# Three unrolled passes over a batch turned into one hardware loop with register-valued semaphore waits

### Which function is being tuned?

```python
x = L0_attn_hidden                               # (4, 512, 256)
x = x + attn(layernorm(x), memory, Wq, Wk, Wv, Wo, log_beta, ...)
x = x + ffn(layernorm(x), ln1_w, ..., sd_w)

# attn: memory attention
K = (layernorm(memory) @ Wk.T) per head;  V = (layernorm(memory) @ Wv.T) per head
for _ in range(3):
    scores = einsum('bhsd,hnd->bhsn', xi, K) * beta
    xi = einsum('bhsn,hnd->bhsd', entmax15(scores), V)
out = xi.reshape(B, S, H * hd) @ Wo.T

# ffn: causal attention, then experts
attn = softmax(causal(q k^T / sqrt(128)));  x = x + (attn v) @ wo
t = rmsnorm(x);  cw = top-6 of softmax(t @ gate_w.T), normalised
out = x + sum_e cw_e * expert_e(t) + shared(t)
```

### What was edited?

The three written-out passes become the body of one hardware loop `nc.Fori(0, 3)`, with b = i + 1 as an expression of the loop's register. Every wait whose threshold holds b now compares with a value that the engine's sequencer works out in registers, on each engine for itself; the slices of `x_all`, `mean` and `scale` and the output's address that hold b become register-valued too. At 17 places an explicit `nop(nofuse=True)` is put behind such a wait, so that the wait isn't carried by the instruction that follows. The steps that get the tokens of the coming b ready (`if coming`) now run in the last pass too, on data that nobody uses. Names of tiles lose their b. The arithmetic of the passes, its order, the tiles' sizes and the DMAs stay.

```diff
 def place(b):
-    return B - 1 if b == 0 else b - 1
+    return B - 1 if isinstance(b, int) and b == 0 else b - 1
...
     dve.wait_ge(step_done, steps.value(i, steps.n))
+    dve.nop(nofuse=True)
     for t in range(lo, hi):
         dve.bn_aggr(m.mv[:, t, :], m.bn[:, t, :]).then_inc(step_done, 1)
...
             def sweep(pair, k, s, i):
                 if i == 0:
                     pool.wait_ge(m.tau_ready, b * (STEPS * 2 * EVALS) + (turn(s, pair) * EVALS + k))
+                    pool.nop(nofuse=True)
...
             def sweep(pair, k, s, i):
                 if i == 0:
                     act.wait_ge(m.tau_ready, b * (STEPS * 2 * EVALS) + (turn(s, pair) * EVALS + k))
+                    act.nop(nofuse=True)
...
                 dve.wait_ge(m.stats_done, stats_n.value(b, stats_n.n))
+                dve.nop(nofuse=True)
...
             def finals(t, s):
                 dve.wait_ge(m.small_done, small_n.value(b, small_n.n))
+                dve.nop(nofuse=True)
                 final(t, s)
...
                     pool.wait_ge(m.rinv_ready, b * (H * TB) + (h * TB + t + 1))
+                    pool.nop(nofuse=True)
...
             for h in range(H):
                 head(b, h)
-            if coming:
-                transpose_inputs(pe, m, ps, ident, b + 1, PAIRS[0], 4)
+            transpose_inputs(pe, m, ps, ident, b + 1, PAIRS[0], 4)
...
             def maximum(b, h, t):
                 dve.wait_ge(m.scores_done, (b * H + h) * TB + (t + 1))
+                dve.nop(nofuse=True)
...
-            if coming:
-                normalise_inputs(dve, m, x_all, stats, b, b + 1)
+            normalise_inputs(dve, m, x_all, stats, 0 if isinstance(b, int) else b, b + 1)
...
         causal_attention(nc, m, io, ps, x_all, stats, consts, 0, "first")
-        for b in range(1, B):
+        with nc.Fori(0, B - 1) as i:
+            b = i + 1
             memory_attention(nc, m, io, out, ps, x_all, fold, stats, consts, b, beside=True)
-            causal_attention(nc, m, io, ps, x_all, stats, consts, b, f"of_{b}")
+            causal_attention(nc, m, io, ps, x_all, stats, consts, b, "rest")
         experts_alone(nc, m, ps, io, out, x_all, stats, consts, B - 1)
```

More of the change, by code:

```diff
@@ L405, in load_first @@
 def load_first(sp, m, b):
-    if b == B:
+    if isinstance(b, int) and b == B:
         return
-    if b > 0:
+    if not (isinstance(b, int) and b == 0):
         sp.wait_ge(m.qk_done, b * (2 * H))
+        sp.nop(nofuse=True)
     load_head(sp, m, 0, m.first_w)
 def load_early(sp, m, b):
-    if b == B:
+    if isinstance(b, int) and b == B:
         return
@@ L523, in __init__ @@
         self.wgu = m.w_parts
[L524 to L527, removed]
+        self.wd = tile(f"wd_{self.lag}", [P, BUFS, D])
+        self.cwB = tile(f"cwB_{self.lag}", [P, BUFS, S])
+        self.act_g = tile(f"act_g_{self.lag}", [P, 2, S])
+        self.hidden = tile(f"hidden_{self.lag}", [P, 2, S])
     def load_weights(self, sp, n):
@@ L832, in memory_attention @@
     with ctx:
-        tile = lambda n, s, d=F32: ctx.enter_context(nc.sbuf_tensor(f"{n}_{beside}_{b}", s, d))
+        tile = lambda n, s, d=F32: ctx.enter_context(nc.sbuf_tensor(f"{n}_{beside}", s, d))
         hT = m.hT
@@ L850, in memory_attention @@
         ident = consts[0]
-        router = Router(nc, ctx, m, ps, io, stats, b - 1, f"beside_{b}") if beside else None
+        router = Router(nc, ctx, m, ps, io, stats, b - 1, "beside") if beside else None
         experts = Experts(nc, ctx, m, ps, io, out, b - 1, ((6, 7), (6, 7))) if beside else None
@@ L1526, in causal_attention @@
         w_head = (m.first_w, m.w_parts[:, DC, :, :, :, :])
-        split = Split(m, io, m.tT, [tile(f"parts_beside{e}", [P, 2, PART], F32R) for e in range(2)]) if b == 0 else None
+        split = Split(m, io, m.tT, [tile(f"parts_beside{e}", [P, 2, PART], F32R) for e in range(2)]) if isinstance(b, int) else None
         hT_hi, hT_lo = m.tT_hi, m.tT_lo
@@ L1546, in split_units @@
             return range(min(GU_FROM + 2 * h, UNITS), min(GU_FROM + 2 * h + 2, UNITS))
-        coming = b + 1 < B
         VALUE_BANKS = (6, 7, 0, 6)
@@ L1639, in transpose_prob @@
                         pe.wait_ge(m.pT_act_saved, g * 2 + 1)
-                        if b > 0 or h > 0:
+                        if not (isinstance(b, int) and h == 0):
                             pe.wait_ge(m.pT_lo_saved, g)
@@ L1694, in _ @@
             attend(b, H - 1)
-            if coming:
-                pe.wait_ge(m.hT_ready, (b + 1) * TB + 2)
-                transpose_inputs(pe, m, ps, ident, b + 1, PAIRS[1], 4)
+            pe.wait_ge(m.hT_ready, (b + 1) * TB + 2)
+            transpose_inputs(pe, m, ps, ident, b + 1, PAIRS[1], 4)
             pe.wait_ge(m.o_saved, b * H + (H + 2))
@@ L1702, in _ @@
                 output(t, range(H))
-            if coming:
-                pe.wait_ge(m.hT_ready, (b + 1) * TB + TB)
+            pe.wait_ge(m.hT_ready, (b + 1) * TB + TB)
             transpose_y(pe, m, ps, ident, b, 0, TB - 1)
@@ L1735, in _ @@
                 head(b, h)
-            if coming:
-                keep_inputs(act, m, ps, stats, b + 1, PAIRS[:1], (4, 4))
+            keep_inputs(act, m, ps, stats, b + 1, PAIRS[:1], (4, 4))
             save_prob(b, H - 1)
             save_o(b, H - 1)
-            if coming:
-                keep_inputs(act, m, ps, stats, b + 1, PAIRS[1:], (4, 4))
+            keep_inputs(act, m, ps, stats, b + 1, PAIRS[1:], (4, 4))
         @block.vector
```

### Where does the old version spend its time?

One profiled execution on the slowest core, in us unless ns is written; L12 is line 12 of the kernel. 1 busy time (PEld: TensorE's weight loads), 2 busy tenths in 40 slices (PEclk: granted clock), 3 DMA queues, 4 the chain that ended last, 5 costly groups with the idle time before them and its releaser, 6 DMA issues. The chain is left out here.

```text
span 2009.0 us, 26494 instructions
## 1 busy us (share of the span) xinstructions
PE 1808.5 (90%) x8514; PEld 1479.4 (74%) x8514; DVE 1353.7 (67%) x4187; ACT 1024.1 (51%) x2449; POOL 615.9 (31%) x1048
## 2 busy tenths in 40 slices
PE   7764589999899999999999999999999989999898
PEld 6553477778777777778777777777777777777787
DVE  5999975444999985443899985543899986453311
ACT  2666645552666654552577653553467753554111
POOL 0445515540344331220234431221243441222022
PEclk9898699999999999999999999999999999999899
DMA  4222217731223313220222233220232221420264
GB/s 134 79 79 94 79 63 258 254 133 51 83 92 99 104 61 115 74 74 27 88 93 92 92 98 103 76 74 11 67 121 92 92 84 54 145 75 22 94 211 150
DMA packets 87096, 195.26 MB, mean 97 GB/s; under 512 B 10352, under 2 KB 37744, under 8 KB 86960
## 3 DMA queue, kind: packets, MB, share of 16 engines
q1 hardware_dynamic: 84272, 191.47, 28.4%
q10 hardware_dynamic: 2688, 2.11, 0.3%
HBM read 165.62 MB, written 27.92 MB: 96 GB/s over the span
## 5 line engine op out<-in xcount | busy, mean ns | idle before, releaser
L586 PE MATMUL bank<-tT_hi,w_parts 128*128 128x512 f32 x800 | 290.8, 424 | 19.1 <-ACT act_g L604 10.2
L1286 DVE BATCH_NORM_STATS2 bn_True<-r_True 128x6 f32<-128x512 f32 x432 | 268.7, 691 | 2.3 <-ACT r_True L1134 2.3
L896 POOL TENSOR_SCALAR r_True<-R_True,tau_True 128x256 f32<-128x256 f32 x432 | 196.7, 475 | 170.9 <-DVE tau_True L1312 170.9
L1134 ACT ACTIVATE r_True<-R_True,neg_tau_True 128x256 f32<-128x256 f32 x432 | 179.4, 498 | 85.1 <-DVE tau_True L1312 85.1
L569 POOL TENSOR_TENSOR act_g<-act_g,cwB 128x512 f32<-128x512 f32 x88 | 111.9, 1271 | 353.0 <-ACT act_g L604 353.0
L1580 POOL TENSOR_SCALAR prob_of<-prob_of,rinv_of 128x128 f32<-128x128 f32 x192 | 100.4, 542 | 333.2 <-DVE rinv_of L1774 333.2
L951 PE MATMUL bank<-fold_G,wT_True 128*128 128x256 f32 x768 | 175.7, 382 | 26.5 <-ACT R_True L1124 18.1
L586 PEld LDWEIGHTS bank<-tT_hi,w_parts 128*128 128x128 f32 x800 | 154.5, 193 | 57.0 <-issue 12.1
L596 PE MATMUL bank<-wd,hidden 128*128 128x256 f32 x800 | 190.3, 382 | 1.2 <-DVE hidden L612 1.2
L1124 ACT ACTIVATE R_True<-bank,one_less_max_True 128x256 f32<-128x256 f32 x288 | 111.8, 471 | 155.8 <-DVE one_less_max_True L1266 155.8
L951 PEld LDWEIGHTS bank<-fold_G,wT_True 128*128 128x128 f32 x768 | 143.0, 190 | 52.0 <-issue 25.6
(11 more groups left out here) (264 smaller groups left out, 3826.2 us busy)
## 6 DMA issues: line engine op xcount, KB each, us to landing
w_parts<-halves SPq DMA_DIRECT2D x132, 512.0 KB, 3.4
first_w<-halves SPq DMA_DIRECT2D x32, 512.0 KB, 3.2
w_parts<-halves SPq DMA_DIRECT2D x16, 1024.0 KB, 5.8
halves<-parts_beside_first SPq DMA_DIRECT2D x25, 512.0 KB, 2.9
wd<-in_wd SPq DMA_DIRECT2D x100, 128.0 KB, 3.5
halves<-parts_False SPq DMA_DIRECT2D x24, 512.0 KB, 2.9
cwB<-cw_dram SPq DMA_DIRECT2D x32, 256.0 KB, 4.0
tT<-in_units SPq DMA_DIRECT2D x25, 256.0 KB, 3.6
```

What stands on the lines that cost most here:

```text
L586: last = pe.matmul(self.ps[bank[which]][:, :], self.wgu[:, n % BUFS, w, which, c, :], t[:, c, :], start=(i == 0), stop=(i == len(terms) - 1))
L896: last = pool.tensor_scalar(r[:, i, j, e, :], R[:, pair[i], j, e, :], BIG, tau[:, i, 2 * j + e:2 * j + e + 1], ALU.min, ALU.max)
L1134: last = act.activation(r[:, i, j, e, :], R[:, pair[i], j, e, :], ACT.Relu, bias=neg_tau[:, pair[i], 2 * j + e:2 * j + e + 1])
L1286: dve.bn_stats(bn[:, k % 2, i, j, :], r[:, i, j, :, :].rearrange("p e n -> p n e")).then_inc(m.stats_done, 1)
```

### How long did it take before?

| what | value |
|---|---|
| time, median of 3 runs (lowest to highest) | 2010.18 us (2004.6 to 2010.93) |
| the profiled execution: its time, its span | 2010.93 us, 2009.0 us |
| mean granted TensorE clock, share of full speed | 0.970 |
| instructions in the span | 26494 |
| TensorE matmul (PE) busy | 1808.5 us, 90% |
| TensorE weight load (PEld) busy | 1479.4 us, 74% |
| VectorE (DVE) busy | 1353.7 us, 67% |
| ScalarE (ACT) busy | 1024.1 us, 51% |
| GpSimd (POOL) busy | 615.9 us, 31% |

### Did it help?

Slower: a run takes 0.92% more time than it did.

The changed kernel takes 2027.8 us (median of 4 runs, 2023.39 to 2031.88) against 2010.24 us (4 runs) for the one before: ratio 1.0092, interval 1.0077 to 1.0107. It is slower by 17.6 us. Slower was forecast, but 57 us of it. Single runs of one kernel spread by 3 to 9 us, and a trace shows one of them: the kept one of the changed kernel is 19.5 us longer than the kept one before (spans of 2028.5 and 2009.0 us), so its parts add up to 19.5 us and not to 17.6.

What follows compares the result with a forecast made beforehand. TensorE was taken to bound the looped part, with little to spare. 19 us from VectorE's chains, 27 from TensorE's waits, 9 from the back edge and under 2 of extra preparation made 57 us: 2067 us, range 2018 to 2160.

Steps and rivals of the forecast that it cites:

- Slower, not the same or faster: Whole kernel: chances 0.87 for slower by over 0.3%, 0.08 for within 0.3%, 0.05 for faster by over 0.3%.
- The strongest way to the other side: Sequencers run ahead, hiding all register work, and shorter code fetches more smoothly: about 2005 us; chance of faster 0.05, within 0.3% 0.08.
- Register work in VectorE's chains: Some 320 chained waits a pass, 0.04 us more per step: 38 us in three passes, 19 us reaching the end.
- TensorE's own waits: Some 600 waits a pass, 1,800 in all, at a guessed 0.015 us each as instructions queue ahead: 27 us.
- the extra preparation: Steps readying the coming b's tokens, now also run in the last pass: under 2 us.
- The slack: TensorE's spare time, taken as little: busy 187.87 of 190 us in a causal stage, 333.79 of 360 in a memory stage.
- The back edge: At each of three loop turns all engines start the body anew with empty queues: a guessed 3 us each, 9 us.

Runs made afterwards that it cites:

- The one pause of 3.23 us: Kernel before, with TensorE, VectorE, ScalarE and GpSimd waiting at the start of b = 2 and b = 3 for one small DMA: 2018.43 us, ratio 1.0056.

### Why was the prediction right in direction and wrong in size?

The main cause of the 17.6 us is two costs, of like size as far as the runs tell. One is the loop's taken back edge, paid twice: each engine with a long body stands still behind it (TensorE's branch took 3.88 and 3.75 us, 0.083 us when not taken), most likely because its instructions are fetched anew, and TensorE, idle for 4.5 us or a little more, then runs at a lower clock for some microseconds (32 matmuls in 9.97 and 8.86 us instead of 7.14). Told of its branch ahead of time, with nothing else changed, the loop kernel took 2018.3 us, 8.4 us less by the ratios (give or take 4 us). The other is that semaphore thresholds are registers' values: the three passes written out, with all the register work and no branch, took 0.54% (0.40 to 0.68%) more than the kernel before, 10.8 us.

**Slower, not the same or faster: right.** The strongest way to the other side was that all register work hides and the shorter instruction stream fetches more smoothly. Almost all of VectorE's register instructions do hide (2124 of 2157 lie under an operation), but the fetch gets no smoother: the instruction queues moved 185 packets instead of 136, and where TensorE has a gap of 4.5 us behind the loop's edge the written-out kernel with the same register work has one of 0.64.

**Register work in VectorE's chains, 19 us at the end: too large by three.** The step that failed is that each dependent step gets 0.04 us longer. It got no longer: 0.21 us from start to start, as before, but for nine steps in three passes, which are worth 1.6 us together and not 38. The register instruction (0.040 us) starts just after the operation ahead of it and is done before that operation's 0.17 us are over. Yet with these thresholds and those of VectorE's waits for ScalarE's and GpSimd's tiles in registers, and no others, the unrolled kernel took 6.6 us (4.2 to 9.0) more, nops included, of which the nops alone account for 1.2 us. Where the other 5 us enter isn't visible as one wait and stays open.

**TensorE's own waits, 0.015 us for each of 1,800, 27 us: too large by at least three.** The count failed first: TensorE executed 972 register instructions in the three passes, not one for each of 1,800 waits. With all other thresholds in registers, on every engine, the unrolled kernel took 5.8 us (3.4 to 8.0) more, nops and the extra preparation included. That is an upper bound for TensorE: 6 ns for each of the 972, 8 ns at the top of the interval. Then a cost per wait was multiplied by the number of waits, but only a wait on the path of the moment can move the end, and the sum had no step that asked which ones those are. The slack was misread too: the stretch of 360 us that was taken for a memory stage holds 68 us of a causal one; the memory stage itself lasts 285.6 us, and TensorE is idle for 24 of them. What the trace shows instead is a small growth where the engines hand over the threshold: in 540 us GpSimd's waits for it grew from 66.3 to 70.5 us, ScalarE's from 35.9 to 38.2 us.

**The back edge, 3 us each, 9 us in all: near in sum, by luck, as two errors cancel.** The edge is taken twice and not three times, as the third turn falls through. It costs 6.0 and 7.0 us where it stands, 4.2 to 4.3 us of gap and the rest in clock, which the prediction had not named; and "all engines start anew with empty queues" wasn't the reason. The kernel before has the same barrier of all engines at this place and a gap of only 0.30 us behind it. The gap comes from the taken branch: with the hint it was 1.19 us.

**The sum.** 57 us were forecast, and 17.6 measured: the terms for register work were 46 us and measure 11, the edge 9 us and measures 8 by times; the extra preparation, taken as under 2 us, is within the 11. What stays open is the exact split: the times give 10.8 us for registers and 7.6 us for edges, each give or take 3 or 4 us, while the stages of one trace give 8 and 11 us. No run says that one of them is clearly the larger.

### What carries over to other kernels?

Before a long unrolled body becomes a hardware loop, count the taken back edges and price each by the stall behind it (4.2 us of TensorE's time here) and by what the idle time does to the clock behind it; then try the branch hint first, since here it took the stall from 4.5 to 1.2 us and kept the clock up. Don't price register-valued waits by their number: the register instruction mostly hides under the operation ahead, and here 0.5% is what some two thousand of them on VectorE and as many on the others cost together. A trace of the kernel before shows neither cost, but it does show whether a barrier already stands where the edge will be, and what it costs.

### What did the runs show of the hardware?

- A taken back edge of a long body: 3.75 and 3.88 us in TensorE's branch, 3.6 to 3.7 us from branch to next instruction on VectorE, 2.8 us on ScalarE, 3.4 and 3.9 us on GpSimd, 0.3 us on SyncE with its body of 181 instructions. The prefetch hint cut TensorE's branch to 0.35 to 0.39 us.
- TensorE idle for 4.45 to 4.77 us worked for a while at the lower clock behind all four taken edges of two traces of the loop (granted clock 0.83 and 0.66 over 10 us in the first; 9.83 to 9.97 us for 32 matmuls instead of 7.15 at three of the edges, 8.86 us at the fourth). The one pause of 3.23 us left it at 1.00, the one of 4.11 us didn't (0.93 over 24 us).
- A register instruction takes 0.032 us on TensorE and 0.040 us on VectorE, and on VectorE 2124 of 2157 lie under the operation ahead.
